# A flamingo block of four layers on one core: gathered expert tiles kept in SBUF and turned once, early norm rows, gates straight from x

### What is the reference?

```python
x = x + tanh(g_xattn[1]) * ssm(ctx_1024, layernorm(x), ...)      # y * silu(z), z = layernorm(x)
x = x + tanh(g_ffn[1]) * lora_per_token(layernorm(x), A, B, W, bias)
x = x + tanh(g_xattn[2]) * cross_attention(layernorm(x), ctx_1024, ...)
x = x + tanh(g_ffn[2]) * moe_8_experts(layernorm(x), ...)
x = x + tanh(g_xattn[3]) * ssm(ctx_1024, layernorm(x), ...)
x = x + tanh(g_ffn[3]) * moe_3(layernorm(x), ...)

def moe_3(hidden_states, gate_w, Wg, Wu, Wd, cWg, cWu, cWd):
    w, sel = _routing(x, gate_w)       # softmax, top 4 of 32 experts, weights sum to 1
    cw_large = zeros((T, 32)).at[rows, sel].add(w)
    cw_small = zeros((T, 16)).at[rows, sel // 2].add(w)
    return _moe(x, Wg, Wu, Wd, cw_large) + 0.05 * _moe(x, cWg, cWu, cWd, cw_small)

def _moe(x2d, Wg, Wu, Wd, cw):
    g = einsum('th,ehi->eti', x2d, Wg)
    u = einsum('th,ehi->eti', x2d, Wu)
    a = silu(g) * u * cw.T[:, :, None]
    return einsum('eti,eih->th', a, Wd)
```

### What was edited?

One buffer `rows32` of 32 tiles holds `y`, `yT`, `ctxT` and `x` in turn, and in layer 3 all 32 gathered tiles. TensorE turns each of them once, ScalarE copies the turned tile back into its place in `rows32`, and each step copies its tile from there to `e_xgT` by an index from a register; the store to `e_sorted` and the loads from it are gone. In the gates ScalarE takes silu(rstd * x - mean * rstd) from `x`, so VectorE writes no normalised rows there; in layer 1 ScalarE's gates stand ahead of its `ssm_lin` copies. At the ends of layers 1 and 2 part of the normalised rows is written before the last tile's add.

```diff
-        x = sb("x", [P, NT, D])
-        y = sb("y", [P, NT, D])
-        yT = sb("yT", [P, HD, T])
-        ctxT = sb("ctxT", [P, T])
+        rows32 = sb("rows32", [P, 32, D])
+
+        def flat_rows(at, n):
+            return rows32[:, at:at + n, :].rearrange("p a d -> p (a d)")
+
+        y = rows32[:, 0:NT, :]
+        yT = flat_rows(NT, NT).rearrange("p (h n) -> p h n", h=HD)
+        ctxT = flat_rows(2 * NT, T // D)
+        x = rows32[:, 32 - NT:32, :]
...
-        def norm_dve(dve, k):
-            for j in range(NT // 2):
+        def norm_dve(dve, k, pairs=range(NT // 2)):
+            for j in pairs:
...
-        win_rows = sb("win_rows", [P, 2, HC, C])
+        win_rows = flat_rows(22, 2).rearrange("p (m c n) -> p m c n", m=2, c=HC)
...
-        winT = sb("winT", [P, 2 * HC, P])
+        winT = flat_rows(20, 2).rearrange("p (a n) -> p a n", a=2 * HC)
...
+        z_shift = sb("z_shift", [P, NT])
+
         def gated_act(act, m, k):
             for b in range(B):
                 act.wait_ge(s_y, NT * k + TPB * (b + 1))
-                nc.scalar.activation(z_gate[:, TPB * b:TPB * (b + 1), :], y[:, TPB * b:TPB * (b + 1), :],
-                                     ACT.Silu).then_inc(s_z_silu, 1)
+                for i in range(TPB * b, TPB * (b + 1)):
+                    last = nc.scalar.activation(z_gate[:, i, :], x[:, i, :], ACT.Silu, bias=z_shift[:, i:i + 1], scale=rstd[:, i:i + 1])
+                last.then_inc(s_z_silu, 1)
+
+        def gated_shift(dve, k, b):
+            dve.wait_ge(s_rstd, NT // 2 * k + b + 1)
+            tiles = slice(TPB * b, TPB * (b + 1))
+            nc.vector.scalar_tensor_tensor(out=z_shift[:, tiles], in0=moments[:, tiles, 0], scalar=-1.0, in1=rstd[:, tiles],
+                                           op0=ALU.mult, op1=ALU.mult).then_inc(s_y, TPB)
 
         def gated_dve(dve, m, k):
 
             if m:
-                norm_dve(dve, k)
+                for b in range(B - 1):
+                    gated_shift(dve, k, b)
                 dve.wait_ge(s_ssm_red_y, B * HC)
             else:
-                norm_dve(dve, k)
                 dve.wait_ge(s_ssm_y, B * HC)
             for b in range(B + 1):
+                if b == 1:
+                    gated_shift(dve, k, B - 1)
...
                 norm_stats(dve, range(TPB * b, TPB * (b + 1)), s_f0_x, b + 1)
+                if b:
+                    gated_shift(dve, 2, b - 1)
...
+                if i == NT - 1:
+                    norm_dve(dve, 4, range(B - 1))
                 add(i)
...
             keys(0, 0, (4, 5), 0)
+            pe.wait_ge(s_l1_x, NT)
             norm_pe(pe, 4, 3)
...
-            norm_dve(dve, 4)
+            norm_dve(dve, 4, (B - 1,))
...
             mixed_copy(end - 1, B - 1)
+            norm_dve(dve, 5, range(B - 2))
             add(end - 1, B - 1)
             norm_stats(dve, range(3 * TPB, 4 * TPB), s_x_add, end)
...
-            norm_dve(dve, 5)
+            norm_dve(dve, 5, range(B - 2, B))
...
-        e_xg = y
-        e_new = yT[:, :, :].rearrange("p h n -> p (h n)").rearrange("p (t d) -> p t d", d=D)
+        LEAD = 8
+        e_first = [t + max(0, t - 1) // (T // P) for t in range(FULL)]
...
-        e_ye = ctxT[:, :].rearrange("p (r n) -> p r n", r=4)
+        e_ye = scan_y[:, 0:4 * D].rearrange("p (r n) -> p r n", r=4)
...
-            rows = e_sorted.rearrange("(t p) d -> t p d", p=P)
-
-            def keep(t):
-                wait(sp, s_e_sort[t % RING], 16 * (t // RING + 1))
-                sp.dma_start(rows[t, :, :], e_new[:, t % XR, :]).then_inc(s_e_kept[t % 4][0], 16)
-
-            keep(0)
-            keep(1)
-            wait(sp, s_e_tab, 2)
-            wait(sp, s_e_kept[0], 16)
-            for t in range(1, RUN):
-                if t + 1 < FULL:
-                    keep(t + 1)
-                if t < FULL:
-                    wait(sp, s_e_kept[t % 4], 16 * (t // 4 + 1))
-                if t >= XR:
-                    wait(sp, s_e_T, t - XR + 1)
-                of = sp.value_load(e_tile[0:1, t:t + 1], min_val=0, max_val=FULL - 1)
-                sp.dma_start(e_xg[:, t % XR, :], rows[ds(of, 1), :, :].rearrange("a p d -> p (a d)")).then_inc(s_e_xg[t % XR][0], 16)
...
-            LATE = XR + 3
-            for t in range(RUN + LATE):
-                if t < FULL:
-                    if t >= RING:
-                        wait(pool, s_e_sort[t % RING], 16 * (t // RING))
-                    if t >= XR:
-                        wait(pool, s_e_kept[t % 4], 16 * ((t - XR) // 4 + 1))
-                    if t == XR:
-                        wait(pool, s_e_T, 1)
-                    nc.gpsimd.indirect_dma_start(
-                        out=e_new[:, t % XR, :], out_offset=None, in_=y_rows,
-                        in_offset=bass.IndirectOffsetOnAxis(ap=slots[:, t:t + 1], axis=0),
-                        oob_is_err=True).then_inc(s_e_sort[t % RING][0], 16)
-                if t >= LATE:
-                    scatter(t - LATE)
+            def gather(t):
+                if t >= RING:
+                    wait(pool, s_e_sort[t % RING], 16 * (t // RING))
+                if t == FULL - NT:
+                    wait(pool, s_e_init, 16)
+                nc.gpsimd.indirect_dma_start(
+                    out=rows32[:, t, :], out_offset=None, in_=y_rows,
+                    in_offset=bass.IndirectOffsetOnAxis(ap=slots[:, t:t + 1], axis=0),
+                    oob_is_err=True).then_inc(s_e_sort[t % RING][0], 16)
+
+            for s in range(RUN):
+                for t in range(FULL):
+                    if e_first[t] == s + LEAD or (s == 0 and e_first[t] < LEAD):
+                        gather(t)
+                if s == 0:
+                    wait(pool, s_e_slots, 2)
+                scatter(s)
...
-            def turn(t, r, turns):
-
-
-                if t:
-                    wait(pe, s_e_xg[r], (turns + (r > 0)) * 16)
-                    rows = e_xg[:, r, :]
-                else:
-                    wait(pe, s_e_sort[0], 16)
-                    rows = e_new[:, 0, :]
-                if not (static(t) and t < 2):
-                    wait(pe, s_e_xgT, t - 1)
+            def turn(u):
+                wait(pe, s_e_sort[u % RING], 16 * (u // RING + 1))
+                if u >= 2:
+                    wait(pe, s_e_res, u - 1)
                 for h in range(HD):
-                    last = nc.tensor.transpose(bank[t_bank(r)][:, h * P:(h + 1) * P], rows[:, h * P:(h + 1) * P], ident[:, :])
+                    last = nc.tensor.transpose(bank[u % 2][:, h * P:(h + 1) * P], rows32[:, u, h * P:(h + 1) * P], ident[:, :])
                 last.then_inc(s_e_T[0], 1)
-
-            def t_bank(r):
-                return r % 2
...
-            turn(0, 0, 0)
+            turn(0)
+            turn(1)
             wait(pe, s_e_slots, 2)
 
             def step(t, k, turns):
                 if k == 0:
                     read.clear()
-                if not (static(t) and t + 1 >= RUN):
-                    turn(t + 1, (k + 1) % XR, turns + (k + 1) // XR)
+                for u in range(FULL):
+                    if e_first[u] == t + 2:
+                        turn(u)
...
+            def tile_copy(u):
+                wait(act, s_e_T, u + 1)
+                nc.scalar.copy(rows32[:, u, :], bank[u % 2][:, 0:2 * P]).then_inc(s_e_res[0], 1)
+
             def xgT_copy(t, r):
-                wait(act, s_e_T, t + 1)
-                if not (static(t) and t < 4):
+                wait(act, s_e_res, sum(first <= t for first in e_first))
+                if t >= 4:
                     wait(act, s_e_gu, t - 3)
-                nc.scalar.copy(e_xgT[:, r, :], bank[r % 2][:, 0:2 * P]).then_inc(s_e_xgT[0], 1)
+                of = act.value_load(e_tile[0:1, t:t + 1], min_val=0, max_val=FULL - 1)
+                nc.scalar.copy(e_xgT[:, r, :], rows32[:, ds(of, 1), :].rearrange("p a d -> p (a d)")).then_inc(s_e_xgT[0], 1)
...
+            tile_copy(0)
+            tile_copy(1)
+            wait(act, s_e_tab, 2)
             xgT_copy(0, 0)
 
             def step(t, k, turns):
+                for u in range(FULL):
+                    if e_first[u] == t + 2:
+                        tile_copy(u)
                 if not (static(t) and t + 1 >= RUN):
                     xgT_copy(t + 1, (k + 1) % 4)
...
             f0_more_act(act)
             ssm_u_act(act, 1)
             ssm_dbl_act(act, 1)
+            gated_act(act, 0, 2)
             ssm_lin_act(act, 1)
-            gated_act(act, 0, 2)
             for h in range(2):
                 ssm_dt_act(act, 1, 0, h)
```

More of the change, by code:

```diff
@@ L828, in flamingo_kernel @@
         f0_sums = [nc.dram_tensor(f"f0_sums{e}", [T + CAP, D], F32, kind="Internal").ap() for e in range(SUMS)]
-        e_sorted = nc.dram_tensor("e_sorted", [4 * T, D], F32, kind="Internal").ap()
         e_sums = [nc.dram_tensor(f"e_sums{e}", [T + CAP, D], F32, kind="Internal").ap() for e in range(2)]
@@ L2319, in flamingo_kernel @@
```

(5 more changed lines are left out.)

### What did one profiled run look like?

The page is one execution under the profiler, slowest core; times in us unless marked ns, Lnnn a source line. Parts: engine busy times, 40 slices in busy tenths (PEclk is TensorE's granted clock), DMA queues, the critical chain, the costliest instruction groups (busy, mean ns, idle before and its releaser), DMA issues.

```text
span 1273.3 us, 18231 instructions
## 1 busy us (share of the span) xinstructions
PE 1068.6 (84%) x5382; PEld 834.3 (66%) x5382; DVE 822.8 (65%) x1515; ACT 677.3 (53%) x1718; POOL 675.0 (53%) x452
## 2 busy tenths in 40 slices
PE   6576788778747978999999999798999746999993
PEld 3455577656514766888888888665555444888883
DVE  3892799689779751666666565859998683333332
ACT  4466555444554235778787777467663124333331
POOL 2105888888823232444454545429997103786653
PEclk8888799899958998999999999989999857999997
DMA  6494999897440013011101110305542993877655
GB/s 189 140 199 120 238 287 292 214 278 175 55 131 1 1 51 92 16 59 51 54 18 55 54 50 2 104 1 154 153 141 55 268 270 101 182 166 130 104 73 132
DMA packets 153171, 154.49 MB, mean 121 GB/s; under 512 B 35188, under 2 KB 140396, under 8 KB 153076
## 3 DMA queue, kind: packets, MB, share of 16 engines
q1 hardware_dynamic: 129092, 123.04, 33.5%
q0 software_dynamic: 22896, 29.24, 14.2%
q10 hardware_dynamic: 1088, 1.05, 0.2%
HBM read 123.11 MB, written 30.18 MB: 120 GB/s over the span
## 4 chain that ended last, share of the span: by engine, by line
PE 54%; POOL 16%; DVE 12%; issue 8%; DMA 5%; ACT 3%; SPq 0%; POOLq 0%; DVEq 0%; ACTq 0%
PE bank L2496 8%; POOL f_sums L1023 6%; PE bank L1600 4%; PE bank L1696 4%; PE bank L1685 4%; PE bank L1663 4%; POOL arena L1009 4%; PE bank L1589 2%; DMA f_sums<-arena,put 2%; PE bank L1618 2%; PE bank L1674 2%; PE bank L2125 2%; PE bank L2514 2%; PE bank L2516 2%; POOL arena L560 2%
## 5 line engine op out<-in xcount | busy, mean ns | idle before, releaser
L540 DVE TENSOR_TENSOR_SCAN arena<-arena 128x1024 f32<-128x1024 f32 x64 | 155.3, 2427 | 19.7 <-issue 12.2
L1023 POOL DMA_INDIRECT f_sums<-arena,put x64 | 124.0, 1937 | 22.8 <-issue 17.7
L560 POOL TENSOR_TENSOR arena<-arena 128x1024 f32<-128x1024 f32 x32 | 82.4, 2574 | 88.8 <-DVE arena L540 88.8
L2393 POOL DMA_INDIRECT e_sums<-ctxT,put x63 | 98.7, 1567 | 57.0 <-DVE ctxT L2695 40.1
L1009 POOL DMA_INDIRECT arena<-y_rows,slots x64 | 82.8, 1294 | 67.2 <-DVEq L1224 45.9
L2496 PE MATMUL bank<-arena,ssm_y 128*128 x504 | 108.4, 359 | 0.4 <-issue 0.4
L518 ACT ACTIVATE arena<-arena,ssm_A 128x255 f32<-128x255 f32 x256 | 108.0, 498 | 0.2
L2125 PE MATMUL bank<-yT,arena 128*128 128x512 f32 (+1 forms) x224 | 103.2, 605 | 3.3 <-ACT arena L2056 3.3
L570 PE MATMUL bank<-arena,ident 128*128 128x256 f32 x256 | 72.2, 431 | 33.9 <-DVE arena L560 30.5
L2689 DVE TENSOR_TENSOR ssm_y<-ssm_y,bank 128x256 f32<-128x256 f32 x63 | 26.6, 422 | 114.2 <-ACT ssm_y L2571 68.1
L529 DVE TENSOR_TENSOR arena<-arena 128x1024 f32<-128x1024 f32 x64 | 94.3, 1473 | 0.0
(11 more groups left out here) (343 smaller groups left out, 2722.8 us busy)
## 6 DMA issues: line engine op xcount, KB each, us to landing
arena<-bc_rows SPq DMA_DIRECT2D x64, 512.0 KB
y<-e_sorted SPq DMA_DIRECT2D x62, 128.0 KB
arena<-in_L_ffn_w_gate_dram SPq DMA_DIRECT2D x16, 256.0 KB
arena<-in_L_ffn_w_up_dram SPq DMA_DIRECT2D x16, 256.0 KB
arena<-in_L_ffn_w_down_dram SPq DMA_DIRECT2D x16, 256.0 KB
x<-in_L_ffn_w_gate_dram SPq DMA_DIRECT2D x16, 256.0 KB
y<-in_L_ffn_w_up_dram SPq DMA_DIRECT2D x16, 256.0 KB
yT<-in_L_ffn_w_down_dram SPq DMA_DIRECT2D x16, 256.0 KB
```

The costliest lines, as they stand in the source:

```text
L540: nc.vector.tensor_tensor_scan(ssm_h[:, j % 2, :], ssm_decay[:, j % 2, :], ssm_in, 0.0, ALU.mult, ALU.add).then_inc(s_ssm_h, 1)
L560: ops.tensor_tensor(ssm_hC_buf[:, j % 2, :], ssm_h[:, j % 2, :], ssm_C[:, g % 2, :], ALU.mult).then_inc(s_ssm_hC, 1)
L1023: nc.gpsimd.indirect_dma_start(out=f0_sums[m % SUMS], out_offset=bass.IndirectOffsetOnAxis(ap=put[:, m:m + 1], axis=0), in_=f0_ye[:, n % R ...
L2393: nc.gpsimd.indirect_dma_start(out=e_sums[t % 2], out_offset=bass.IndirectOffsetOnAxis(ap=put[:, t:t + 1], axis=0), in_=e_ye[:, t % 4, :], ...
```

### What were the times without the change?

| | before |
|---|---|
| time, median of 3 | 1278.52 us (1273.51 to 1278.64) |
| profiled execution, its own time | 1275.05 us |
| its span | 1273.3 us |
| TensorE busy | 1068.6 us (84%) |
| VectorE busy | 822.8 us (65%) |
| ScalarE busy | 677.3 us (53%) |
| GpSimd busy | 675.0 us (53%) |
| mean granted TensorE clock | 0.914 |
| moved by DMA | 154.49 MB |

### What did the forecast say?

TensorE was taken to bound layer 3's experts, its chain of waits holding nothing else. The terms 6.8 + 4.6 + 2.9 + 2.0 + 2.0 = 18.3 us took 1278.5 to 1260 us, range 1252 to 1272.

### Did it help?

Faster: a run takes 1.3% less time than it did.

| | before | changed |
|---|---|---|
| time, median | 1276.95 us (1273.51 to 1278.64, 4 runs) | 1261.62 us (1256.50 to 1262.57, 4 runs) |
| ratio | | 0.9872 (0.9851 to 0.9893) |
| its profiled execution | 1275.05 us | 1262.57 us |
| its span | 1273.3 us | 1260.3 us |
| mean granted TensorE clock | 0.914 | 0.915 |

The change makes the kernel 15.3 us faster, 1.3%; the interval is 13.7 to 19.0 us. The forecast was 18.3 us and a time of 1260 us.

A forecast was written before the change was run, and what follows sets the result against it.

The forecast's parts named there:

- 31 fewer pairs of transposes in the loop: Layer 3's expert loop: 32 tiles turned once instead of one per step in 63 steps, 31 x 0.22 = 6.8 us.
- GpSimd's work "fits" in TensorE's step: Layer 3's expert loop: GpSimd's scatters, about 1.55 us each, were to fit too in a 2.6 us step.
- Gathers straight into SBUF, without the trip through DRAM: Start of layer 3's expert loop: third tile turned about 2.6 us behind the first, at 1067.8, 4.6 us less.
- ScalarE, with a second copy and a register load: Layer 3's expert loop: four copies make 1.5 us of a 2.6 us step, so no wait was expected.
- the case against it: Layer 3's loop: ScalarE's register load makes ScalarE the bound, steps of 3.15 us, 1288 us; slower overall was given 0.04.
- Normalised rows ahead of the last add before layer 2's experts: Before layer 2's experts: half of eight rows fill a gap and TensorE turns two pairs of tiles earlier, 2.9 us.
- Layer 1's gates: Layer 1's gates: normalised rows vanish, but linear copies behind ScalarE's gates delay the softplus; 2.0 us of 2.67 remain.
- Layer 3's gates: Layer 3's gates: the first product then waits only for ScalarE's first two silus, 2.0 us.
- Before layer 2's attention: Before layer 2's attention: ScalarE's squares hold the copies, so 0 us gained.

### Why was the prediction right, and the step that missed?

The main cause of the outcome: TensorE's own instructions bound the loop over layer 3's experts, but for some ten steps, and the change takes work and a wait off TensorE. A pair of transposes is worth 0.22 us of a 2.82 us step; with a pair added back in 29 late steps of the changed kernel the steps went from 2.60 to 2.82 us and the loop from 170.85 to 176.62 us. At the loop's start a trip through DRAM is gone, 4.77 us. With only the tiles kept in SBUF and turned once the kernel took 1268.17 us against 1278.26 us, 10.1 us less. The rest comes from the early normalised rows and the gates: with them alone it took 1272.54 us, 5.7 us less.

The forecast was 1260 us, and the kernel took 1261.62. The sum came so near in part by luck, as its largest term was 2.2 us too high and the profiled execution gained about 1.4 us that the change doesn't explain.

Point by point:

- **31 fewer pairs of transposes in the loop were to bring 6.8 us.** The price of a pair was right, the term was mis-sized: the loop gained 4.63 us. The step that missed is that GpSimd's work "fits" in TensorE's step, read off its scatters of 1.55 us alone. While tiles are still gathered, a step holds a gather too, and both with their issue take 3.20 us against TensorE's 2.82. The lead of the gathers wore off by tile 24, and about ten steps ran at up to 3.95 us. With gathers 12 steps ahead instead of 8 the loop took 167.86 us, 7.6 us less than before. Of these, 7.0 are behind the first three steps and 0.6 in them, where TensorE's granted clock rose from 0.50 to 1.00 earlier.
- **Gathers straight into SBUF, without the trip through DRAM, were to bring 4.6 us at the loop's start.** Measured 4.77: the third tile was turned 2.5 us after the first, as forecast from the gathers' pace.
- **ScalarE, with a second copy and a register load, was to hold no one up in the loop; the case against it was steps of 3.15 us and 1288 us.** Right: once the tiles are turned, the steps take 2.60 us with the register load in each, and with ScalarE's work unchanged the earlier gathers alone took the irregular steps away.
- **Normalised rows ahead of the last add before layer 2's experts were to bring 2.9 us.** Measured 3.2: from VectorE's last add to TensorE's first expert products it is 13.01 us before (823.57 to 836.58) and 9.83 us in the changed kernel (824.59 to 834.42). Four of the rows went into a gap on VectorE, as these rows of the changed kernel's timeline show; TensorE turned the first four tiles at 824.36 us, while the last add was still to start. In the kernel before it began to turn them 2.9 us after the last add's start, as the last row, from its timeline, shows.

```profile
822.92 0.42 DVE L1874 COPY arena<-bank 128x256 f32<-128x256 f32 x1
823.26 1.37 DVE L207 TENSOR_SCALAR rows<-rows,moments,rstd 128x256 f32<-128x256 f32 x4
...
824.36 1.90 PE L226 MATMUL bank<-ident,rows 128*128 128x128 f32 x8
...
824.59 0.88 DVE L1883 SCALAR_TENSOR_TENSOR rows<-bank,x_inv,rows 128x256 f32<-128x256 f32 x2
...
826.47 1.94 PE L221 MATMUL bank<-ident,y 128*128 128x128 f32 x8 [2.94 <-issue]
```

- **Layer 1's gates were to bring 2.0 us, the 2.67 us of eight normalised rows less a later softplus.** Right: 2.27 us from layer 0's last add to GpSimd's add of the bias (16.35 against 18.62 us), and 2.0 us left at the end of the feed-forward block. ScalarE's softplus work did start later, counted from layer 0's last add (6.81 against 5.97 us), and VectorE then waited 1.27 us for a ScalarE copy.
- **Layer 3's gates were to bring 2.0 us.** Mis-sized: from VectorE's last add of layer 2 to the first transposes of the gated rows it is 1.2 us less (5.73 against 6.91 us). The eight normalised rows are gone, but VectorE's product ahead of these transposes waits for ScalarE, which now takes one silu for each tile, eight in 4.04 us, where four of two tiles each took 2.57 us. No run isolates how much of the missing 0.8 us this is. The timeline of the changed kernel, and ScalarE's row before:

```profile
1008.00 4.04 ACT L626 ACTIVATE rows<-rows,z_shift,rstd 128x256 f32<-128x256 f32 x8 [8.75 <-DVE z_shift L632]
...
1009.19 0.69 DVE L649 TENSOR_TENSOR rows<-rows,ssm_y 128x512 f32<-128x512 f32 x1 [0.62 <-ACT rows L626]
...
1010.57 2.57 ACT L618 ACTIVATE y<-y 128x512 f32<-128x512 f32 x4 [9.30 <-DVE y L202]
```

- **Before layer 2's attention the change was to bring nothing, as ScalarE's squares hold up its copies.** The trace shows 0.8 us, from the last feed-forward products to the first query products (10.87 against 11.70 us), but that is TensorE's granted clock. The second eight transposes wait for ScalarE's copy in both kernels, and from the feed-forward products to them it is 9.1 us in both. They take 1.94 us at a granted clock of 0.50 before and 1.11 us at 1.00 in the changed kernel. The kernel with gathers 12 steps ahead has the instructions of the changed one here and took 1.94 and 11.69 us again. So the step was right. The three kernels in this order:

```profile
475.14 1.94 PE L221 MATMUL bank<-ident,y 128*128 128x128 f32 x8 [1.83 <-ACT yT L268]
477.26 1.11 PE L226 MATMUL bank<-ident,rows 128*128 128x128 f32 x8 [2.70 <-ACT rows L273]
479.06 1.94 PE L226 MATMUL bank<-ident,rows 128*128 128x128 f32 x8 [2.70 <-ACT rows L273]
```

From layer 0's end on the changed kernel's trace is 17.1 us shorter against 18.3 forecast; the errors of the terms are -2.2 in the loop and -0.8 in layer 3's gates, and +0.8 before layer 2's attention, +0.3, +0.2 and about +0.5 elsewhere. In the last of these, 0.6 us are in layer 3's routing, from the gates' first transposes to the first gather: 48.38 us in the changed kernel and 48.99 to 49.13 in all five others, two of which have its instructions there. From 36 to 42 us into that stretch the mean granted clock was 0.97 in the changed kernel and 0.70 to 0.79 in the others. So 0.8 of the 17.1 us, and by these figures the 0.6 too, are the clock of this one execution, and the terms that the change explains (2.0, 3.2, 1.2, 4.8 and 4.5 us) come to 15.7, where the medians differ by 15.3 us. Layer 0 spreads by more than any of these terms: three kernels with the same instructions there ended it at 370.20, 371.64 and 377.36 us.

### What carries over to other kernels?

Where the chain of waits holds one engine's instructions alone, an instruction removed is worth its full step on the chain, even where that engine's busy share hardly moves. When the engine that bounds the loop gets faster, add up everything that the next engine does in one of its steps, not only its longest instruction, and see how long a lead lasts: 0.38 us a step ate some 5 us of lead in 15 steps, and a longer lead cost nothing here, as GpSimd was idle for 5.9 us ahead of its first scatter. Splitting an instruction to give each tile its own scale and bias has a price that the removed work has to pay first: here 4.04 us of ScalarE instead of 2.57. And before a difference of under 1 us between two traces is put down to the change, compare the granted clock of the stretch, and the same stretch in another kernel with the same instructions.

### What did the runs show of the hardware?

- GpSimd's indirect DMAs have their price on GpSimd itself: 0.94 to 1.06 us for a gather of 128 rows of 1 KB, 1.55 to 1.62 us for a scatter with an add of the same size, and 0.30 us between two of them. A gather's data landed 2.8 us after its start in the median (2.7 to 3.8), when GpSimd had long gone on. The Trainium skill says the same (page "Perfetto Trace Analysis", section "DMA Instruction — SWDGE (GPSIMD)"): the profiler's end of such an instruction is when the descriptors are written, not when the data has moved. The page "DMA: Bandwidth & Descriptors" of the Trainium skill (section "Anatomy of one DMA — SWDGE (gpsimd) path") gives a fit of 2.0 us plus the bytes over 436 GB/s, which would be 2.3 us for these 128 KB, an estimate; the trace has 2.8. The same section calls the writing of descriptors small and variable; for these indirect transfers the measurement decides otherwise, as 1.02 and 1.57 us of GpSimd with their issue set the pace of ten steps.
- The step in which TensorE waited for a tile cost more than the wait: the weight load waited 0.38 us, and after the transposes at 1147.47 us another 0.67 us went by for which the profile shows no reason. The regular steps have no such gap.
- The same eight 128x128 transposes in fp32 took 1.11 us at a granted clock of 1.00 and 1.94 us at 0.50. In two kernels with the same instructions up to there the clock had fallen at that point in one and not in the other, after TensorE had waited 2.70 us in both.
- Layer 0, whose chain runs through GpSimd's scatters, ended anywhere from 366 to 377 us in six profiled executions. A change of 2 us is not to be read off one time of this kernel; a stretch between two events in the trace shows it.
